# One-core attention block: three small sums moved to another PSUM bank, output weights split in pieces, and the last projection spread over eight periods

## What was changed

- The two group products and the folded bias go to the unused second half of the attention's own bank (`sum_bank`) and are issued ahead of the period's dense chunks; the transposes of the next period, no longer its scores, wait until VectorE has read them. VectorE reads them right behind the scaling of the attention.
- The folded bias moves from step 16 to step 40 of batch 0.
- The output weights are loaded in two transfers and made into halves by channel tile: four ACT operations in periods 5 and 6, four DVE operations in periods 6, 7, 10 and 12.
- In the last batch the `"t"` chunks take eight periods, 24 to 31, and none is left behind the loop. The first three of them cover the two channel tiles that are ready; the last products of those three parts cover two channel tiles.
- VectorE inverts the row sums one period later, behind the scaling and ahead of the period's low halves.

The diff, cut to what matters (`...` marks what is left out):

```diff
...
 MEAN_STEP, VARIANCE_STEP, AFFINE_STEP = 20, 24, 30
-FOLD_STEP = 16
-PARTIAL = 5
+FOLD_STEP = 40
+PROJ_HI = {5: (0, 1), 6: (2, 3)}
+PROJ_LO = {6: 0, 7: 1, 10: 2, 12: 3}
+EARLY = 3
 LAST_SCALED = [1, 3]
...
-        return (j, "t", 0, j - PERIODS + PARTIAL)
+        return (j, "t", 0, j - PERIODS + N_PROJ)
...
+    def sum_at(b, j):
+        if b == 0 and 2 * j == FOLD_STEP:
+            return "f", 0, 0
+        if b < B - 1 and 2 * j in (MEAN_STEP, VARIANCE_STEP):
+            return "g", 0, int(2 * j == VARIANCE_STEP)
+        return None
...
         for j in range(PERIODS):
+            if sum_at(b, j):
+                signal(b, *sum_at(b, j), 0)
             for at, chunk, piece in work_at(b, j):
                 signal(at, *chunk[1:], piece)
-            if b == 0 and 2 * j == FOLD_STEP:
-                signal(b, "f", 0, 0, 0)
-            if b < B - 1 and 2 * j in (MEAN_STEP, VARIANCE_STEP):
-                signal(b, "g", 0, int(2 * j == VARIANCE_STEP), 0)
     LOOP_DONE = len(DONE)
-    for part in range(PARTIAL, N_PROJ):
-        signal(B - 1, "t", 0, part, 0)
...
         att_in = att[:].rearrange("p a b c -> p (a b c)").bitcast(F32)
-        w_proj_in = att_in[:, 0:CT * C].rearrange("p (c o) -> p c o", c=CT)
+        w_proj_in = [att_in[:, (2 * n + 1) * CT // 2 * C:(2 * n + 2) * CT // 2 * C].rearrange("p (c o) -> p c o", c=CT // 2)
+                     for n in range(2)]
...
+        def sum_bank(quarter):
+            return turned[:, {1: 1, 2: 0, 3: 3}.get(2 * HB * B - quarter, 0), QUARTER:HALF]
...
+        def partial_place(number):
+            return proj_place((number + N_PROJ - EARLY) % N_PROJ)
+        def partial_of(part):
+            return (part + EARLY) % N_PROJ
...
                 elif kind == "t":
-                    o, n0 = proj_place(part)
+                    o, n0 = partial_place(part)
                     if part == 0:
+                        pe.wait_ge(att_lo, HB * b + 4)
+                    if part == EARLY:
                         pe.wait_ge(att_lo, HB * b + 5)
-                    if part == CT:
+                    if part == EARLY + CT:
                         pe.wait_ge(att_lo, HB * b + 6)
...
                     n0 += first_position
-                    for c in range(CT - 1):
-                        last = split_product(bank, lambda i: w_proj[:, i, c, o * P:(o + 1) * P],
-                                             lambda i: att[:, i, c, n0:n0 + width], c, CT - 1)
+                    if part < EARLY:
+                        for c in range(2):
+                            last = split_product(bank, lambda i: w_proj[:, i, c, o * P:(o + 1) * P],
+                                                 lambda i: att_spare[:, i, c, n0 - HALF:n0 - HALF + width], c, 2)
+                    else:
+                        for c in range(CT - 1):
+                            last = split_product(bank, lambda i: w_proj[:, i, c, o * P:(o + 1) * P],
+                                                 lambda i: att[:, i, c, n0:n0 + width], c, CT - 1)
                 elif kind == "l":
...
                         pe.wait_ge(att_lo, HB * B - 1 + part // CT)
-                    last = split_product(bank, lambda i: w_proj[:, i, CT - 1, o * P:(o + 1) * P],
-                                         lambda i: att[:, i, CT - 1, n0:n0 + HALF], 0, 1)
+                    from_pair = 2 if partial_of(part) < EARLY else CT - 1
+                    for c in range(from_pair, CT):
+                        last = split_product(bank, lambda i: w_proj[:, i, c, o * P:(o + 1) * P],
+                                             lambda i: att[:, i, c, n0:n0 + HALF], c - from_pair, CT - from_pair)
                 elif kind == "p":
...
                         pe.wait_ge(att_lo, HB * b - 1)
-                        pe.wait_ge(w_ready, len(W_PARTS) + 1)
+                        pe.wait_ge(w_ready, len(W_PARTS) + CT)
                     if part == CT:
...
-                    if not final and c - 4 == MEAN_STEP:
-                        pe.wait_ge(gn_done, 20 * b + 33)
-                    if not final and c - 4 == VARIANCE_STEP:
-                        pe.wait_ge(gn_done, 20 * b + 37)
-                    if first and c - 4 == FOLD_STEP:
-                        pe.wait_ge(bias_folded, 1)
                     score_tile(c)
...
+                if not final and 2 * j - 2 == MEAN_STEP:
+                    pe.wait_ge(gn_done, 20 * b + 33)
+                if not final and 2 * j - 2 == VARIANCE_STEP:
+                    pe.wait_ge(gn_done, 20 * b + 37)
+                if first and 2 * j - 2 == FOLD_STEP:
+                    pe.wait_ge(bias_folded, 1)
                 turn_tile(J, 1)
...
                     attend(J // 2 - 3)
+                if sum_at(b, j):
+                    dense_chunk(b, (0, *sum_at(b, j)), sum_bank(J // 2 - 3))
                 for k, (at_batch, chunk, piece) in enumerate(work_at(b, j)):
...
-                if (not final and 2 * j in (MEAN_STEP, VARIANCE_STEP)) or (first and 2 * j == FOLD_STEP):
-                    pe.wait_ge(probs_ready, 2 * J + 3)
-                    if first and 2 * j == FOLD_STEP:
-                        dense_chunk(b, (0, "f", 0, 0), scores[:, 0, 0:HALF])
-                    else:
-                        dense_chunk(b, (0, "g", 0, int(2 * j == VARIANCE_STEP)), scores[:, 0, 0:HALF])
...
-            for part in range(PARTIAL, N_PROJ):
-                dense_chunk(B - 1, (PERIODS + 1, "t", 0, part), last_proj_bank(part))
             pe.wait_ge(pT_lo, 4 * PERIODS * B)
...
-                if part in (1, 2, 3):
-                    pe.wait_ge(part_biased, DRAINED[(B - 1, "t", 0, part + 4, 0)])
                 if part >= 4:
...
                     normal_hi_at(b, 2 * j)
-                if first and 2 * j == 8:
-                    act.wait_ge(w_proj_loaded, 16)
-                    nc.scalar.activation(w_proj[:, 0, :, :], w_proj_in, ACT.Copy, scale=W_SCALE).then_inc(w_hi, 1)
+                for c in PROJ_HI.get(j, ()) if first else ():
+                    act.wait_ge(w_proj_loaded, 32)
+                    nc.scalar.activation(w_proj[:, 0, c, :], w_proj_in[c // 2][:, c % 2, :], ACT.Copy, scale=W_SCALE)\
+                        .then_inc(w_hi, 1)
                 turned_hi(J, 1)
...
                 if j % 2 and J >= 7:
+                    if sum_at(b, j - 1):
+                        dve.wait_ge(dense_done, dense_count(b, *sum_at(b, j - 1)))
                     scale_att((J - 7) // 2)
                 if first and t == FOLD_STEP + 2:
-                    fold_bias(dense_count(b, "f", 0, 0))
+                    fold_bias(dense_count(b, "f", 0, 0), sum_bank((J - 7) // 2))
                 if not final and t == MEAN_STEP + 2:
-                    gn_mean_read(dense_count(b, "g", 0, 0), scores[:, 0, 0:HALF])
+                    gn_mean_read(dense_count(b, "g", 0, 0), sum_bank((J - 7) // 2))
                 if not final and t == VARIANCE_STEP + 2:
-                    gn_variance(b, dense_count(b, "g", 0, 1), scores[:, 0, 0:HALF])
+                    gn_variance(b, dense_count(b, "g", 0, 1), sum_bank((J - 7) // 2))
+                if j % 4 == 1 and J >= 4:
+                    invert_sums(J // 4 - 1)
                 turned_lo(J, 0)
...
                     qkv_split_hi(b if j else b - 1, chunk)
-                if j % 4 == 0 and J >= 4:
-                    invert_sums(J // 4 - 1)
                 if not final:
...
                     split_v_bias()
-                if first and t == 10:
-                    dve.wait_ge(w_hi, len(W_PARTS) + 1)
-                    nc.vector.scalar_tensor_tensor(w_proj[:, 1, :, :], w_proj_in, W_SCALE, w_proj[:, 0, :, :],
-                                                   ALU.mult, ALU.subtract).then_inc(w_ready, 1)
+                if first and j in PROJ_LO:
+                    c = PROJ_LO[j]
+                    dve.wait_ge(w_hi, len(W_PARTS) + c + 1)
+                    nc.vector.scalar_tensor_tensor(w_proj[:, 1, c, :], w_proj_in[c // 2][:, c % 2, :], W_SCALE,
+                                                   w_proj[:, 0, c, :], ALU.mult, ALU.subtract).then_inc(w_ready, 1)
...
             att_split_hi(HB * B - 1)
-            base = LOOP_DONE + N_PROJ - PARTIAL
+            base = LOOP_DONE
             for part in [n for n in range(N_PROJ) if n not in LAST_SCALED]:
                 dve.wait_ge(dense_done, base + part + 1)
-                dve.wait_ge(part_ready, part + 1)
-                nc.vector.scalar_tensor_tensor(part_sums[:, part, :], last_proj_bank(part), QKV_SCALE,
-                                               part_sums[:, part, :], ALU.mult, ALU.add).then_inc(last_sum[0], 1)
+                dve.wait_ge(part_ready, partial_of(part) + 1)
+                of_part = part_sums[:, partial_of(part), :]
+                nc.vector.scalar_tensor_tensor(of_part, last_proj_bank(part), QKV_SCALE, of_part, ALU.mult, ALU.add).then_inc(last_sum[0], 1)
...
             in_order(period)
```

(37 more changed lines are left out.)

## The computation

```python
x = L0_conv_ref(x)                     # x: (16, 512, 32, 32) f32
# inside:
xn  = (xg - mean) * rsqrt(var + EPS) * norm_g + norm_b     # mean, var per group of 16 channels
qkv = einsum('oc,bcs->bos', qkv_w, xn) + qkv_b
w   = softmax(einsum('bhct,bhcs->bhts', q * scale, k * scale))
a   = einsum('bhts,bhcs->bhct', w, v)
h   = einsum('oc,bcs->bos', proj_w, a) + proj_b
return xf + h
```

## Where the time went without the edit

| what | before |
|---|---|
| time, median of 3 runs | 3388.26 us |
| the profiled execution's own time | 3389.24 us |
| span of its trace | 3387.5 us |
| PE, DVE, ACT, POOL busy | 3335.5, 2994.7, 2730.9, 960.4 us |
| PE busy in 374 to 2960 us | 2584.92 of 2586 us, granted clock 1.00 |
| PE busy in 60 to 160 us | 92.50 of 100 us, granted clock 0.98 |
| PE busy in 160 to 320 us | 151.43 of 160 us, granted clock 0.98 |
| PE busy in 3300 to 3330 us | 24.15 of 30 us, granted clock 0.96 |
| PE idle for ACT's probabilities, whole span | 23.7 us, 13 times |

### Profiler output for the unedited kernel

One profiled execution on the slowest core, in us unless ns is written; L12 is line 12 of the kernel. 1 busy time (PEld: TensorE's weight loads), 2 busy tenths in 40 slices (PEclk: granted clock), 3 DMA queues, 4 the chain that ended last, 5 costly groups with the idle time before them and its releaser, 6 DMA issues.

```text
span 3387.5 us, 126067 instructions
## 1 busy us (share of the span) xinstructions
PE 3335.5 (98%) x54876; PEld 2612.0 (77%) x54876; DVE 2994.7 (88%) x4693; ACT 2730.9 (81%) x4997; POOL 960.4 (28%) x921
## 2 busy tenths in 40 slices
PE   6989999999999999999999999999999999999998
PEld 4777777777777777777777777777777777777776
DVE  8989989898898988989889898898989989898886
ACT  6777878888888788887888888888888878888875
POOL 2222322323232232322323223232232322323222
PEclk9999999999999999999999999999999999999999
DMA  3112221222212222222222212222122221222112
GB/s 122 40 55 78 63 87 50 70 83 69 81 53 69 75 71 87 64 61 64 80 83 61 71 55 86 76 62 81 51 77 80 63 88 50 70 80 69 47 43 85
DMA packets 218789, 237.27 MB, mean 70 GB/s; under 512 B 27776, under 2 KB 153728, under 8 KB 218240
## 3 DMA queue, kind: packets, MB, share of 16 engines
q1 hardware_dynamic: 218240, 229.22, 22.8%
HBM read 136.33 MB, written 34.08 MB: 50 GB/s over the span
## 4 chain that ended last, share of the span: by engine, by line
PE 90%; DVE 7%; ACT 1%; issue 0%; DMA 0%; POOL 0%; DVEq 0%; POOLq 0%; ACTq 0%
PE turned L379 37%; PE turned L490 19%; PE scores L478 18%; PE turned L501 16%; DVE pT L796 3%; DVE neg_max L787 3%; ACT probs L653 1%; ACT pT L665 1%; DVE dev L767 1%; PE scores L379 0%; DVE k_nat L842 0%; DVE att L809 0%; DVE q_nat L842 0%; DVE w_qkv L879 0%; DVE stats L751 0%
## 5 line engine op out<-in xcount | busy, mean ns | idle before, releaser
L796 DVE TENSOR_TENSOR pT<-turned,pT 128x512 f16<-128x512 f32 x2048 | 1314.4, 683 | 358.5 <-ACT pT L665 354.5
L665 ACT ACTIVATE pT<-turned 128x512 f16<-128x512 f32 x2048 | 1111.4, 595 | 398.0 <-PE turned L501 379.7
L653 ACT ACTIVATE probs<-scores,neg_max 128x1024 f32<-128x1024 f32 x1024 | 1140.4, 1114 | 128.1 <-DVE neg_max L787 128.1
L787 DVE TENSOR_REDUCE neg_max<-scores 128x1 f32<-128x1024 f32 x1024 | 1201.2, 1215 | 0.0
L501 PEld LDWEIGHTS turned<-ident,probs 64*128 64x128 f32 x16384 | 635.1, 139 | 227.0 <-ACT probs L653 64.0
L478 PE MATMUL scores<-k_nat,q_nat 64*128 64x512 f16 x3072 | 752.8, 378 | 2.1 <-DMA k_swap<-k_nat 1.2
L478 PE MATMUL scores<-k_swap,q_swap 64*128 64x512 f16 x3072 | 748.2, 379 | 0.0
L501 PE MATMUL turned<-ident,probs 64*128 64x64 f32 x16384 | 706.0, 226 | 27.3 <-ACT probs L653 23.7
L379 PE MATMUL turned<-xn,w_qkv 128*64 128x256 f16 (+1 forms) x9144 | 721.5, 310 | 5.5 <-DVE w_qkv L879 5.1
L490 PE MATMUL turned<-pT,v_sb 128*64 128x256 f16 x12288 | 720.0, 274 | 0.1
L490 PEld LDWEIGHTS turned<-pT,v_sb 128*64 128x64 f16 x12288 | 651.6, 110 | 18.0 <-DVE pT L796 0.2
(11 more groups left out here) (75 smaller groups left out, 1752.6 us busy)
## 6 DMA issues: line engine op xcount, KB each, us to landing
x_in<-x SPq DMA_DIRECT2D x240, 256.0 KB, 3.2
q_swap<-q_nat SPq DMA_DIRECT2D x256, 128.0 KB, 2.4
recip_rows<-recip_dram SPq DMA_DIRECT2D x256, 128.0 KB, 3.0
resid<-x SPq DMA_DIRECT2D x128, 256.0 KB, 3.0
out<-out_sb SPq DMA_DIRECT2D x120, 256.0 KB, 2.0
k_swap<-k_nat SPq DMA_DIRECT2D x128, 128.0 KB, 2.4
recip_dram<-recip_turned SPq DMA_DIRECT2D x512, 1.0 KB
att<-att_spare SPq DMA_DIRECT2D x32, 256.0 KB, 2.6
```

Source lines behind the costliest of these rows:

```text
L653: nc.scalar.activation(probs[:, t % 2, :], scores[:, t % 2, :], ACT.Exp, bias=neg_max[:, t % 4:t % 4 + 1], accum_out=row_sum[:, t // 8 % 2 ...
L665: nc.scalar.activation(pT[:, half % 2, 0, :, tile, q0:q0 + HD], turned_bank(J, tile, bank).rearrange("p (s q) -> p s q", q=HD), ACT.Copy). ...
L787: nc.vector.tensor_reduce(neg_max[:, t % 4:t % 4 + 1], scores[:, t % 2, :], AX.X, ALU.max, negate=True).then_inc(max_ready, 1)
L796: nc.vector.tensor_tensor(part[1], turned_bank(J, tile, bank).rearrange("p (s q) -> p s q", q=HD), part[0], ALU.subtract).then_inc(pT_lo, 1)
```

## On the chip

Change in run time: -0.41%.

The changed kernel takes 3374.88 us (median of 6 runs, 3373.14 to 3377.06) against 3388.41 us before on the same chip (3387.61 to 3389.83): 13.5 us less. The ratio is 0.9959, with a 95% interval of 0.9949 to 0.9969. The profiled execution took 3374.76 us.

The account below looks back on a forecast made before the run. The prediction took TensorE to bound the kernel almost everywhere (busy 2584.92 of 2586 us mid-span). Its terms summed to minus 12.4 us, taken as 11.8, giving 3376.5 us, range 3372 to 3382.

Parts of the forecast that it names:

- output weights in pieces: First batch: of the large ACT and DVE operations' 1.80 and 2.65 us in the chain, about 1 us stays: minus 3.3 us.
- folded bias at step 40: Batch 0: its 1.49 us move from a full TensorE to a step where TensorE has slack: minus 1.2 us.
- middle, 15 batches: Each batch but the last: scores at the variance step begin about 0.25 us late, which should vanish: minus 3.5 us.
- behind the start of the last period: The end: 54 products (5.83 us) move into periods 24 to 26, last products grow by 1.9 us: minus 3.9 us.
- clock in the last batch: Periods 24 to 27: a fuller TensorE may keep its clock: minus 0.5 us.
- the late reading of the variance: Variance step: scores wait for g_var, behind reciprocals and scaling on DVE, and begin about 0.25 us late in each batch.
- the reciprocals by themselves: Outside the variance step: moving the reciprocals alone brings nothing, as they lie off the path there.
- The delays that the prediction feared from the new places: Transposes waiting for VectorE's reading, and reciprocals ahead of low halves, delay every eighth or fourth period by 0.1 us or so.
- the wait for the last low half: The end: this wait is covered by the first four last products, though attention and scaling follow closely; no size of its own.

## Review

### Why the prediction was right in its time, and where a step of it failed

The kernel was forecast at 3376.5 us, 11.8 us less; it came to 3374.88, 13.5 us less. Most of that comes from two places. At the end and in the last batch it is 5.5 us, since 54 products no longer stand behind the last period: with the last projection alone put back as before, the changed kernel took 3381.08 us, and its trace needed 5.5 us more from the last variance to the end. In the middle it is 0.34 us in every batch, 5 us in all, and the cause of those is the place of the reciprocals: moved alone in the kernel before, they shortened a batch from 207.77 to 207.37 us, and the kernel took 3383.43 us against 3388.7. The rest, about 4 us, lies in batch 0.

Between the two traces the span fell by 14.5 us. The terms of the forecast against it:

| term | forecast, us | in the traces, us |
|---|---|---|
| output weights in pieces | 3.3 | 1.6 |
| folded bias at step 40 | 1.2 | 1.5 |
| a stretch at the lower clock at 58 us, gone | none | 0.9 |
| middle, 15 batches | 3.5 | 5.1 |
| behind the start of the last period | 3.9 | 5.0 |
| clock in the last batch | 0.5 | 0.5 |

That the sum came so near is in part luck: the weights brought half of what was forecast, the middle and the end more, and the 0.9 us don't come from the change.

- **The middle: more than forecast, and the larger cause priced at nothing.** The prediction gave 3.5 us (15 times its 0.25 us is 3.75) to the late reading of the variance and nothing to the reciprocals by themselves, "as they lie off the path elsewhere". That step failed: the reciprocals alone bring more than the whole term. The distances of two batches form a square:

| distance of two batches, us | reciprocals as before | reciprocals behind the scaling |
|---|---|---|
| sums in the scores' bank | 207.77 | 207.37 |
| sums in the attention's bank | 207.59 | 207.43 |

  The bank alone takes 0.18 us away, the reciprocals alone 0.40, and both together 0.34: once the reciprocals are moved, the bank costs 0.06. There were two waits, and the reciprocals stood in both. The starts of TensorE's scores around them, in the kernel before:

```profile
...
1576.08 0.38 PE L478 MATMUL scores<-k_nat,q_nat 64*128 64x512 f16 x1
...
1582.85 0.39 PE L478 MATMUL scores<-k_nat,q_nat 64*128 64x512 f16 x1
...
1634.68 0.38 PE L478 MATMUL scores<-k_nat,q_nat 64*128 64x512 f16 x1
...
1641.38 0.38 PE L478 MATMUL scores<-k_nat,q_nat 64*128 64x512 f16 x1
...
```

  In the kernel before with the reciprocals alone moved these starts are 1571.76, 1578.31, 1630.21 and 1636.66 us; in the changed kernel with the reciprocals put back, where of the two only the bank is new, 1570.60, 1577.18, 1629.00 and 1635.71. The distances:

| from scores to scores, us | before | reciprocals new, bank as before | bank new, reciprocals as before |
|---|---|---|---|
| at the variance step | 6.77 | 6.55 | 6.58 |
| reciprocal ahead of a normalisation | 6.70 | 6.45 | 6.71 |
| two periods in between | 12.94 | 13.01 | 12.94 |

  At the variance step TensorE's scores waited for VectorE's reading, which stood behind the reciprocal, its transposition and the scaling; that is the wait the prediction read. Either part takes this wait away, the reciprocals 0.22 us and the bank 0.19, and so they don't add up. In one period of each batch, where a reciprocal stands ahead of a normalisation just when GpSimd's low half of q comes due, GpSimd got ahead of the normalisation, which took 1.24 us instead of 0.54, so that the scaling came some 1.07 us late and the next transposes finished 0.25 us late; the prediction missed that one, and only the place of the reciprocals removes it. So the 0.40 us are 0.22 and 0.25, less 0.07 that their new place costs in between. The delays that the prediction feared from the new places, 0.1 us or so in every eighth or fourth period, came to this 0.07 and the bank's 0.06 us per batch. The Trainium skill, "SBUF — State Buffer", section "SBUF: two separate sides", says that VectorE and GpSimd share a pair of ports: of a GpSimd operation and a VectorE operation that runs in a two-port mode or has two inputs in SBUF, the one that starts first holds the pair for its whole instruction, and the other is blocked. The trace agrees in both orders, with 1.24 us for VectorE's operation when it starts second and 1.40 us (for 1.16) for GpSimd's when that does; that it is these ports, and not something else that the two share, no run here shows.
- **The end: right in kind, the term mis-sized.** 3.9 us were forecast for moving 54 products (5.83 us) away and adding 18 (1.9 us). VectorE's last operation came 3.4 us earlier with respect to the last period: the wait for the last low half, which the prediction took as covered, was not quite covered, since VectorE waited 4.59 us for the row sums' reciprocals from DRAM, and TensorE then for GpSimd's low half (0.29 us). With the sums put back in the scores' bank VectorE waited 3.84 us, TensorE not at all, and it came to 3.9 us. But the end of the span came another 1.6 us closer to VectorE's last operation, which the prediction had no term for: 4.05 us before, 2.43 after. It belongs to the projection's new order: in the four traces with the projection in five periods it is 4.03 to 4.05 us, in the four with it in eight 2.4 to 2.7. Before, VectorE made its last four results 0.66 us apart (2.63 us for four), and the last seven of the eight stores of 256 KB left the DMA engines no pause; after, the products come with 1.3 us between the last results, and the stores keep up. The views of the DMA engines, before and after (busy share and GB/s in 40 equal slices of the last 12 and 14 us):

```profile
...
DMA  0000000000000894000699999999999999940000
GB/s 0 0 0 0 0 0 0 0 0 0 0 0 0 341 375 157 0 0 0 253 362 403 362 403 355 410 362 403 348 416 362 396 369 396 369 150 0 0 0 0
...
```

```profile
...
DMA  7000000000000009998089999999199039600000
GB/s 205 12 0 7 9 7 0 0 0 0 0 0 0 0 35 369 375 386 328 6 310 374 381 380 369 392 381 380 47 380 339 12 123 380 246 0 0 0 0 0
...
```

  Before, seven stores' worth runs at some 350 to 416 GB/s without a gap until the end; after, gaps stand between them. What the changed order of the stores has in this wasn't tried.
- **The last batch's clock: as forecast.** 0.5 us were forecast, and the last eight periods brought 0.46 us. Before, the granted clock was 0.96 in 3300 to 3330 us and the scores at 3328.90 took 2.44 us; with products in periods 24 to 26 it stays at 1.00, as in all four traces with the projection in eight periods; in all four with it in five it fell. After:

```profile
...
3300.00:3330.00 30.00, 27.13 (x430) 20.51 (x430) 23.90 (x34) 24.29 (x45) 7.45 (x6) 1.00 0.27 90
...
```

- **The output weights: mechanism right, half of it given back.** 3.3 us were forecast. By estimate the pieces saved 3.2 us, but TensorE's clock, which fell in the same place with one piece as with four, fell now where TensorE had work in the chain: with the weights put back in one piece the stretch was 1.6 us longer and the kernel took 3377.1 us. That batch 0 came out 4.0 us shorter all the same has two more reasons: the folded bias (1.5 us), and a stretch at 58 us in which the kernel before had the lower clock in its trace (scores 2.56 us for 1.29) and the changed one hadn't, so that it was 0.9 us ahead at 65 us. That fall isn't tied to the change: with nothing but the reciprocals moved, which touches only what comes behind that stretch, the kernel before hasn't it either, and with nothing but the folded bias moved it has.
- **The folded bias: right by the trace, not resolved by the time.** 1.2 us were forecast; moved alone, it shortened batch 0 by 1.5 us in the trace. Over the whole execution that kernel gained 0.6 us, within its interval, and its trace shows 0.7 us of the gain lost again in the next batch, where the granted clock fell once more (0.81 and 0.85 in 195 to 205 us). In the changed kernel the bias still stands in the chain with 1.49 us at 173 us, but that batch is 0.33 us shorter than before, like every other.

### What to carry to other kernels

A short operation that nobody waits for can still hold up the bottleneck engine: it delays what stands behind it in its own queue, and it lets another engine start first and block what comes next. So the question for each is not "who waits for it" but "what stands behind it", and the place for it is right behind the operation with the deadline. Two parts of a change that remove the same wait don't add up: take each alone before keeping both; here the reciprocals' place was worth 0.40 us per batch and the sums' new bank, on top of it, minus 0.06. And work of the bottleneck engine behind the last period is worth moving into earlier periods that the other engines bound: here it cost nothing there, and the granted clock didn't fall in them.

### What the runs showed of the hardware

- Which of VectorE and GpSimd was held up went by who came first. The same normalisation took 0.54 us when it began 0.17 us ahead of GpSimd's low half (which then took 1.40 us), and 1.24 us when it began 0.21 us behind it (GpSimd's took 1.16 us, and the normalisation ended 0.29 us behind that). So 0.37 us of small operations ahead of it cost the scaling about 1.07 us.
- TensorE's lower clock cost time here only where its products were in the chain. With the weights in one piece the granted clock was 0.66 in 75 to 80 us, and the chain went through VectorE; with the pieces it was 0.70 in the same stretch and cost 1.6 us. TensorE had been busy for 2.50 of the 5 us before. Where the clock has fallen the scores take 2.44 to 2.56 us instead of 1.29, about the ratio of the two levels, 2.4 and 1.2 GHz.
- Whether the clock falls is not fixed by the kernel's work alone. In 55 to 65 us the granted clock is 0.77 and 0.89 in the kernel before, 0.82 and 0.84 with the folded bias alone moved, and 1.00 with the reciprocals alone moved, though these three do the same work up to there. Six runs of the changed kernel lie between 3373.14 and 3377.06 us, with mean granted clocks of 0.999 and 0.997 in the fastest and the slowest. The Trainium skill, "TensorE: Matmul & The Clock Gate", section "What's actually happening", says that where the clock changes over to full speed varies from run to run for one and the same kernel; the spread of these six runs is in keeping with it.
- Four tiny products between the attention and the dense chunk (0.06 us) cost 0.09 us with what follows: the 24 products behind them took 1.34 us instead of 1.31. Two such places in a batch, 0.03 us each, would make the 0.06 us by which the attention's bank is dearer than the scores' bank.
